# Moving the NF4 scaler transfers of a decoder layer from SyncE's queue to GpSimd

## The chip, the cores and the metric

The kernel runs on one core of one Trainium2 chip. The core has five engines: TensorE (PE in the profile, its weight loads PEld), VectorE (DVE), ScalarE (ACT), GpSimd (POOL) and SyncE (SP), and 16 DMA engines which all of them share. SyncE, ScalarE and GpSimd can issue transfers. Each engine runs its own program in order and meets the others through semaphores. The metric is the device time of one execution in microseconds.

## What is computed

The reference is one decoder layer with batch B = 4, S = 512 tokens and D = 512, post-norm. The work around the change prepares the weights of its third part.

```python
x = layernorm(x + self_attn(x))            # 16 heads of 32, 8 key/value heads, rope; the mask comes to 0 everywhere
x = layernorm(x + cross_attn(x, ctx))      # 16 heads, causal, keys and values from a latent of 128
w1, w2, w3 = nf4_roundtrip(weight1), nf4_roundtrip(weight2), nf4_roundtrip(weight3)   # each 512 x 1408
x = layernorm(x + (silu(x @ w1.T) * (x @ w2.T)) @ w3.T)

def nf4_roundtrip(w):
    blocks = w.reshape(-1, 64)
    scalers = max(abs(blocks), axis=1)               # 11264 for each of the three weights
    centred = (scalers - mean(scalers)).reshape(-1, 64)
    qf = 256 / (2 * max(abs(centred), axis=1))
    q = clip(round(centred * qf[:, None]), -128, 127)
    deq = q / qf[:, None] + mean(scalers)            # the scalers after a second quantisation
    return NF4[nearest(blocks / scalers)] * deq      # 16 levels
```

The scalers are thus needed in two layouts. By rows of the weight, one finds the maxima of 64 and later multiplies. In flat order, 64 neighbours share one factor `qf`.

## The kernel before, in words

**Steps.** Attention runs over 8 batches: b = 0 to 3 are the self attention of the four sequences, b = 4 to 7 the cross attention. Each has 8 steps p = 0 to 7, one pair of heads each; a step (b, p) takes some ten to twenty us. Each engine's program is written out by hand as a loop over (b, p). What is made for batch b + 1 is spread over the steps of batch b.

**A step on TensorE.** `scores` of the step (four units, in two halves), `maxima` of the pair two steps ahead (four units t = 0 to 3, which VectorE reduces at L1643), `weigh` (probabilities times values, L1038) of the pair before and of this one, and between them projections for the next batch. Two pairs of banks of the accumulation memory take turns in a fixed order, `ring_order`. `scores` also needs the row of maxima of its own pair: `turn_maxima` (L999) transposes it, ScalarE copies it (L1396) and issues a small transfer into the stack (L1400).

**Stacks.** For each pair SyncE loads a stack of Q and K parts, six transfers (`load_stacks`, L489 and L497): four high parts and then two low parts. For pairs 0 to 3 of batch 1 they wait for `hi_ok` and `lo_ok` of the unit k0. `maxima(1, 0, 0)`, the first instruction of TensorE that reads stack (1, 0), stands in step (0, 6) behind the first two `scores`.

**GpSimd in batch 0.** It rotates the raw Q and K of batch 1 (`rotate`, L769 to L774) and splits them into high and low halves (`split_turned`, L757 and L759). Both are called by `turn_next`. In step p it splits what was made in p - 1 and rotates what is made in p. Unit k0 is split, and q1 rotated, in step (0, 4). It also divides the attention by its sums (`weighed`, L786 to L790), forms the low half of X (`lo_of_x`, L725, with the next `load_x`, L699), and turns the FFN weights, piece by piece, into weight over scaler: `load_piece` (one transfer at L736, two at L738), `divide` (L742), `store_piece` (L746). There are 24 pieces of 704 columns, and `PIECES_BY_STEP` says how many are done in each step. Two pieces feed four rounds (`load_rows4`, L510, and `rounding` on TensorE), the first in step (1, 1).

**The scalers.** VectorE finds the block maxima until (0, 4) and writes them by rows into `scaln` (L1735). SyncE stores them flat in DRAM: `scalers_flat`, L543, with runs of 8 or 22 elements of two bytes, 16 or 44 bytes. It reads them back as `sc`, 88 partitions of 128 elements for each weight: `scalers_in`, L547. VectorE takes the mean and centres them at the end of (0, 5) (L1748 to L1757). In (0, 6) it quantises (`scales_of_scalers` and `quantise_scalers`, L1761 to L1779) and signals `dq_ok`. SyncE stores this (`quantised_flat`, L552) and in the next step reads it back by rows (`quantised_in`, L558). In (0, 7) VectorE reorders the three weights (`order_dequantised`, L1784), and in (1, 0) TensorE transposes them (`turn_scalers`, L1163), which waits for `dqf_ok`. SyncE then writes them out (L614) and repeats them by rows for the rounds.

The lines of SyncE's program that order this against the stacks are:

```python
if fresh:
    load_stacks(*nxt)
if (b, p) == (0, 4):
    scalers_flat()
```

## Time and profile before

| | |
|---|---|
| median of 3 runs | 1130.01 us (1128.36 to 1130.62) |
| the profiled execution | 1128.36 us |
| its span, first to last instruction | 1126.6 us |
| mean granted clock of TensorE | 0.98 |
| TensorE busy | 1033.4 us, 92% |
| VectorE busy | 756.3 us, 67% |
| ScalarE busy | 471.4 us, 42% |
| GpSimd busy | 446.7 us, 40% |

The times of an instruction in the profile run from the start of the span; a timeline row gives start and length in us, the engine and line, output and inputs, how many instructions were merged (x3), and in brackets how long the engine stood idle before it and for whom. An engine that issues a transfer is not counted as busy with it. A line's own view gives the shortest, median and longest length in ns and from issue to landing in us. The FFN comes last, behind the 64 steps.

### The profile page before, as it was taken

The numbers are of one execution on the slowest core, as the hardware profiler recorded it, in microseconds if no ns is written. First come the engines' busy times: TensorE is split into PE (matmuls) and PEld (weight loads), VectorE is DVE, ScalarE is ACT, GpSimd is POOL, SyncE is SP. The second block draws the span as 40 slices with busy tenths as digits, with TensorE's granted clock in tenths as the row PEclk, the third lists the DMA queues.
The fourth block names the chain that finished last, engine by engine and source line by source line (L and its number), as shares of the span: only waits on it lengthen the run. The fifth ranks groups of instructions, "written<-read, shape, count | busy, mean of one in ns | idle before, by whom it ended". The sixth has DMA issues, their size and how long they took to land.

```text
span 1126.6 us, 17522 instructions
## 1 busy us (share of the span) xinstructions
PE 1033.4 (92%) x6280; PEld 668.2 (59%) x6280; DVE 756.3 (67%) x1569; ACT 471.4 (42%) x578; POOL 446.7 (40%) x481
## 2 busy tenths in 40 slices
PE   8899899998999898998988899888979999999995
PEld 7445455555555444565555556555636888888884
DVE  7678659666966588559776876886754636364535
ACT  3343444654564465546664554566432212112110
POOL 3438675975696663123262332333358200000000
PEclk9899999999999999999999999999989999999998
DMA  6731577386636774645765485667344302011021
GB/s 231 217 86 30 133 198 196 95 239 184 201 81 167 195 209 96 162 99 150 204 153 114 124 206 119 152 161 168 98 141 136 103 1 95 18 38 38 1 75 38
DMA packets 91241, 145.16 MB, mean 129 GB/s; under 512 B 22506, under 2 KB 39154, under 8 KB 90898
## 3 DMA queue, kind: packets, MB, share of 16 engines
q1 hardware_dynamic: 80482, 112.17, 38.2%
q0 software_dynamic: 9360, 31.07, 9.7%
q8 instruction: 51, 0.84, 0.3%
q10 hardware_dynamic: 1312, 0.79, 0.2%
q14 instruction: 36, 0.29, 0.1%
HBM read 78.09 MB, written 23.73 MB: 90 GB/s over the span
## 4 chain that ended last, share of the span: by engine, by line
PE 66%; DVE 20%; DMA 4%; issue 4%; POOL 3%; ACT 3%; ACTq 0%; DVEq 0%; SPq 0%; POOLq 0%
PE att_pv L1038 12%; PE att_scores L975 7%; PE att_scores L1284 7%; PE att_pv L1284 7%; PE att_scores_T L1314 7%; PE att_scores_T L959 6%; PE att_scores_T L961 5%; PE att_scores_T L960 5%; PE att_scores_T L1011 4%; DVE att_mx L1643 4%; PE att_scores_T L1156 2%; DVE att_scores L1638 2%; DVE att_nf_zone L1798 2%; DMA att_nf_home<-nf_reciprocals 1%; DVE att_x_lo L1576 1%
## 5 line engine op out<-in xcount | busy, mean ns | idle before, releaser
L1451 ACT ACTIVATE att_probs<-att_scores_T 128x1024 f32<-128x1024 f32 (+2 forms) x256 | 218.4, 885 | 182.9 <-PE att_scores_T L1011 180.3
L1038 PE MATMUL att_pv<-att_probs,att_v 128*32 128x512 f32 (+3 forms) x1024 | 215.6, 537 | 5.8 <-POOL att_probs L822 5.5
L1038 PE MATMUL att_pv<-att_probs,att_ones 128*32 128x512 f32 (+3 forms) x1024 | 215.5, 537 | 0.0
L1643 DVE TENSOR_REDUCE att_mx<-att_scores 128x2 f32<-128x1024 f32 x124 | 151.5, 1222 | 85.8 <-PE att_scores L975 84.9
L975 PE MATMUL att_scores<-att_k_stack,att_q_stack 96*128 96x256 f32 (+1 forms) x504 | 166.4, 403 | 41.0 <-DVE att_mx L1643 22.6
L1011 PE MATMUL att_scores_T<-att_q_stack,att_k_stack 97*128 97x512 f32 (+2 forms) x512 | 141.2, 386 | 6.7 <-ACT att_v L1357 2.1
L1638 DVE CUSTOM_DVE_ANT_0 att_scores<-att_scores,att_cmask 128x128 f32<-128x128 f32 (+3 forms) x256 | 120.5, 509 | 38.9 <-PE att_scores L975 38.5
L975 PEld LDWEIGHTS att_scores<-att_k_stack,att_q_stack 96*128 96x128 f32 x504 | 87.3, 192 | 91.9 <-DVE att_mx L1638 34.3
L822 POOL TENSOR_SCALAR_AFFINE_SELECT att_probs<-att_probs 128x256 f32<-128x256 f32 x128 | 60.3, 471 | 184.5 <-ACT att_probs L1451 181.3
L1011 PEld LDWEIGHTS att_scores_T<-att_q_stack,att_k_stack 97*128 97x128 f32 x512 | 86.9, 193 | 50.2 <-issue 18.3
L1537 ACT ACTIVATE att_probs<-att_scores 128x512 f32<-128x512 f32 x44 | 26.3, 598 | 207.9 <-PE att_scores L1284 207.9
L1038 PEld LDWEIGHTS att_pv<-att_probs,att_v 128*32 128x32 f32 x1024 | 48.2, 111 | 104.6 <-issue 79.2
L1947 DVE TENSOR_TENSOR att_probs<-att_probs,att_pv 128x512 f32<-128x512 f32 x44 | 30.2, 687 | 109.5 <-PE att_pv L1284 109.5
L786 POOL TENSOR_TENSOR att_pv_raw<-att_pv_raw,att_sums_turned 128x512 f32<-128x512 f32 x32 | 40.9, 1279 | 79.7 <-DVE att_sums_turned L1661 63.5
L959 PE MATMUL att_scores_T<-att_x_hi,att_w_hi 128*128 128x512 f32 x144 | 58.2, 404 | 4.4 <-ACT att_probs L1451 4.4
L959 PE MATMUL att_scores_T<-att_w_hi,att_o_hi 128*128 128x512 f32 x128 | 51.9, 405 | 6.5 <-ACT att_probs L1451 3.5
L961 PE MATMUL att_scores_T<-att_x_hi,att_w_lo 128*128 128x512 f32 x144 | 56.4, 392 | 0.0
L960 PE MATMUL att_scores_T<-att_x_lo,att_w_hi 128*128 128x512 f32 x144 | 56.4, 392 | 0.0
L1429 ACT ACTIVATE att_nf_zone<-att_probs,att_nf_limits 128x1408 bf16<-128x1408 bf16 x28 | 41.0, 1465 | 35.4 <-DMA att_probs<-nf_x 35.4
L961 PE MATMUL att_scores_T<-att_w_hi,att_o_lo 128*128 128x512 f32 x128 | 50.5, 395 | 0.0
L960 PE MATMUL att_scores_T<-att_w_lo,att_o_hi 128*128 128x512 f32 x128 | 50.5, 394 | 0.0
L1389 ACT ACTIVATE att_raw<-att_scores_T 128x1024 f32<-128x1024 f32 x35 | 35.8, 1024 | 31.1 <-PE att_scores_T L961 31.1
(264 smaller groups left out, 2110.0 us busy)
## 6 DMA issues: line engine op xcount, KB each, us to landing
att_q_stack<-att_q_hi SPq DMA_DIRECT2D x128, 128.0 KB, 3.2
att_probs<-nf_x SPq DMA_DIRECT2D x28, 352.0 KB, 3.6
att_nf_home<-nf_reciprocals POOLq DMA_DIRECT2D x48, 176.0 KB, 5.0
att_q_stack<-att_q_lo SPq DMA_DIRECT2D x64, 128.0 KB, 3.6
att_k_stack<-att_k_hi SPq DMA_DIRECT2D x64, 128.0 KB, 3.4
att_nf_home<-nf_x SPq DMA_DIRECT2D x20, 352.0 KB, 3.7
w_nf<-att_nf_zone SPq DMA_DIRECT2D x192, 22.0 KB, 2.8
att_k_stack<-att_k_hi SPq DMA_DIRECT2D x64, 64.0 KB, 3.9
```

The costliest lines, as they stand in the source:

```text
L822: pool.affine_select(out=v, in_=v, compare_op=ALU.is_ge, fill=0.0, base=0, pattern=[[0, 2], [1, P]], channel_multiplier=-1).then_inc(kept, 1)
L959: T.matmul(out, a_hi, b_hi, start=start, stop=False)
L960: T.matmul(out, a_hi, b_lo, start=False, stop=False)
L961: return T.matmul(out, a_lo, b_hi, start=False, stop=stop)
L975: last = T.matmul(sco[:, r, 0:width], qst[0:96, s, r, P * t:P * t + P], kst[0:96, r if crossed(b) else 0, s, 0:width], start=True, stop=True)
L1011: last = T.matmul(bank[:, at:at + S - q0], kst[0:97, r if crossed(b) else 0, s, P * t:P * t + P], qst[0:97, s, r, q0:S], start=True, stop= ...
L1038: last = T.matmul(pv[HD * j:HD * j + HD, sums, q0:S], lhs, pr[:, at:at + S - q0], start=(t == 0), stop=(t == TT - 1))
L1284: last = T.matmul(bank, ffn_weight(w, f, kt), x[:, kt, :], start=kt == 0 and i == 0, stop=kt == KT - 1 and i == 1)
L1314: last = T.matmul(fpy[:, t, :], h[:, g % 2, P * t:P * t + P], ffn_rows(f), start=f == 0 and i == 0, stop=f == FT - 1 and i == 1)
L1451: A.activation(probs_of(b, r)[:, 1024 * h:1024 * h + w], bank[:, 0:w], ACT.Exp, scale=SCALE).then_inc(st_free, 1)
L1638: V.tensor_tensor_reduce(out=sco[:, r, 0:width], in0=sco[:, r, 0:width], in1=cmask[:, S - width:S], scale=1.0, scalar=NEG, op0=ALU.add, op ...
L1643: V.tensor_reduce(mx[:, p % 2, :].rearrange("p (r t) -> p r t", r=2)[:, :, t], sco[:, :, :], AX.X, ALU.max).then_inc(sc_free, 1)
```

## The change

The four transfers of the scalers leave SyncE's program and enter GpSimd's, together with the waits between them. The first two stand in step (0, 4), behind `weighed(1)` and ahead of `turn_next`. The other two stand in step (0, 7), behind `lo_of_x` and `load_x` and ahead of the pieces. VectorE quantises at the end of (0, 6) instead of ahead of its `maxima(1, 0, 2)`, and reorders the dequantised scalers in (1, 0) instead of (0, 7). One piece of the weights moves from (0, 7) to (3, 1). The computation and the layouts stay as they are.

```diff
-PIECES_BY_STEP = [(0, 0, 0, 0, 0, 0, 1, 2), (1, 2, 1, 1, 0, 1, 1, 2), (1, 2, 1, 0, 0, 1, 1, 2), (1, 1, 1, 1, 0, 0, 0, 0)]
+PIECES_BY_STEP = [(0, 0, 0, 0, 0, 0, 1, 1), (1, 2, 1, 1, 0, 1, 1, 2), (1, 2, 1, 0, 0, 1, 1, 2), (1, 2, 1, 1, 0, 0, 0, 0)]
@@ SyncE: the four functions and their calls go
-            def scalers_flat():
-                sp.wait_ge(scaln_ok, NW)
-                for w in range(NW):
-                    sp.dma_start(flat_rows(flat, w), by_row(scaln, w)).then_inc(flat_out, 16)
-            def scalers_in():
-                sp.wait_ge(flat_out, 16 * NW)
-                sp.dma_start(sc.rearrange("p (w x) -> p w x", w=NW),
-                             flat.rearrange("w (p x) -> p w x", p=SB)).then_inc(sc_in, 16)
-            def quantised_flat():
-                sp.wait_ge(dq_ok, 1)
-                sp.dma_start(flatq.rearrange("w (p x) -> p w x", p=SB),
-                             dq.rearrange("p (w x) -> p w x", w=NW)).then_inc(flatq_out, 16)
-            def quantised_in():
-                sp.wait_ge(flatq_out, 16)
-                for w in range(NW):
-                    sp.dma_start(by_row(dqn, w), flat_rows(flatq, w)).then_inc(dqn_in, 16)
...
-                    if (b, p) == (0, 4):
-                        scalers_flat()
-                    if (b, p) == (0, 5):
-                        scalers_in()
-                    if (b, p) == (0, 6):
-                        quantised_flat()
-                    if (b, p) == (0, 7):
-                        quantised_in()
@@ GpSimd: in the loop over (b, p), ahead of turn_next
+                    if (b, p) == (0, 4):
+                        pool.wait_ge(scaln_ok, NW)
+                        for w in range(NW):
+                            pool.dma_start(flat_rows(flat, w), by_row(scaln, w)).then_inc(flat_out, 16)
+                        pool.wait_ge(flat_out, 16 * NW)
+                        pool.dma_start(sc.rearrange("p (w x) -> p w x", w=NW),
+                                       flat.rearrange("w (p x) -> p w x", p=SB)).then_inc(sc_in, 16)
+                    if (b, p) == (0, 7):
+                        pool.wait_ge(dq_ok, 1)
+                        pool.dma_start(flatq.rearrange("w (p x) -> p w x", p=SB),
+                                       dq.rearrange("p (w x) -> p w x", w=NW)).then_inc(flatq_out, 16)
+                        pool.wait_ge(flatq_out, 16)
+                        for w in range(NW):
+                            pool.dma_start(by_row(dqn, w), flat_rows(flatq, w)).then_inc(dqn_in, 16)
@@ VectorE
-                    if (b, p) == (0, 6):
-                        scales_of_scalers()
-                        quantise_scalers()
...
-                    if (b, p) == (0, 7):
+                    if (b, p) == (1, 0):
                         order_dequantised()
...
                     if (b, p) == (0, 5):
                         mean_of_scalers()
                         centre_scalers()
+                    if (b, p) == (0, 6):
+                        scales_of_scalers()
+                        quantise_scalers()
```

## Rows read from the trace of the kernel before

**Rows 1.** The page's first part: busy us (share of the span) of each engine.

```profile
PE 1033.4 (92%) x6280; PEld 668.2 (59%) x6280; DVE 756.3 (67%) x1569; ACT 471.4 (42%) x578; POOL 446.7 (40%) x481
```

**Rows 2.** Timeline of PE, 106 to 124 us: start, length, line, idle before.

```profile
117.55 0.70 PE L975 MATMUL att_scores<-att_k_stack,att_q_stack 96*128 96x512 f32 x2 [0.48 <-DVE att_mx L1643]
...
122.19 0.73 PE L975 MATMUL att_scores<-att_k_stack,att_q_stack 96*128 96x512 f32 x2 [1.88 <-DVE att_mx L1643]
```

**Rows 3.** Timeline of POOL, 98 to 125 us.

```profile
107.83 1.03 POOL L757 CAST att_k_hi<-att_turned 128x1024 fp32r<-128x1024 f32 x1
...
108.95 2.39 POOL L759 TENSOR_TENSOR att_k_lo<-att_turned,att_k_hi 128x1024 fp32r<-128x1024 f32 x1
```

**Rows 4.** Timeline of SP's queue, 98 to 172 us.

```profile
113.11 0.59 SPq L489 DMA_DIRECT2D att_q_stack<-att_q_lo  x1
...
113.75 0.60 SPq L497 DMA_DIRECT2D att_k_stack<-att_k_lo  x1
...
128.59 0.30 SPq L552 DMA_DIRECT2D nf_scalers_q<-att_nf_zone  x1
```

**Rows 5.** Single lines: L543, L497 from 112 to 120 us, L558.

```profile
L543 SPq DMA_DIRECT2D nf_scalers<-att_nf_zone x3: 383/641/688, 102.9 to 104.0; - x3
DMA to landing us min/median/max: 4.9/7.1/7.6
...
L497 SPq DMA_DIRECT2D att_k_stack<-att_k_hi x4: 584/598/812, 111.6 to 117.0; - x4
DMA to landing us min/median/max: 2.3/2.4/2.6
...
L558 SPq DMA_DIRECT2D att_nf_zone<-nf_scalers_q x3: 589/697/970, 133.3 to 134.6; - x3
DMA to landing us min/median/max: 2.6/2.8/3.1
```

**Rows 6.** Single line L736, an issue by POOL.

```profile
L736 POOL DMA_DIRECT2D att_c_in<-w_t x12: 537/542/590, 122.6 to 401.8; - x12
```

**Rows 7.** Timeline of DVE, 115 to 145 us, the end of step (0, 5).

```profile
117.32 1.52 DVE L1748 TENSOR_SCALAR att_nf_zone<-att_nf_zone 128x3 bf16<-128x3 f32 x1
...
120.45 0.55 DVE L1757 TENSOR_REDUCE att_nf_zone<-att_nf_zone 88x6 bf16<-88x384 bf16 x1
```

**Rows 8.** Busy time by stretches; last three columns: granted clock, DMA share, GB/s.

```profile
57.00:60.00 3.00, 1.29 (x5) 0.59 (x4) 1.62 (x2) 2.26 (x3) 3.00 (x2) 1.00 0.74 246
60.00:63.00 3.00, 3.00 (x18) 0.56 (x16) 1.23 (x1) 0.49 (x1) 3.00 (x2) 0.61 0.49 127
63.00:66.00 3.00, 3.00 (x18) 1.60 (x18) 0.65 (x1) 1.58 (x2) 0.74 (x2) 0.83 0.43 63
```

**Rows 9.** Timeline of DVE, 115 to 145 us, steps (0, 6) and (0, 7).

```profile
125.40 0.19 DVE L1761 RECIPROCAL att_nf_zone<-att_nf_zone 88x6 f32<-88x6 bf16 x1
...
128.48 1.22 DVE L1643 TENSOR_REDUCE att_mx<-att_scores 128x2 f32<-128x1024 f32 x1
...
131.74 1.23 DVE L1643 TENSOR_REDUCE att_mx<-att_scores 128x2 f32<-128x1024 f32 x1 [1.43 <-PE att_scores L975]
...
134.33 1.23 DVE L1643 TENSOR_REDUCE att_mx<-att_scores 128x2 f32<-128x1024 f32 x1 [1.36 <-PE att_scores L975]
...
140.04 0.46 DVE L1784 CAST att_nf_zone<-att_nf_zone 128x88 f32<-128x88 bf16 x3
```

**Rows 10.** Timeline of PE, 130 to 152 us.

```profile
136.11 0.71 PE L975 MATMUL att_scores<-att_k_stack,att_q_stack 96*128 96x512 f32 x2
...
142.92 1.20 PE L1011 MATMUL att_scores_T<-att_q_stack,att_k_stack 97*128 97x512 f32 x4 [1.54 <-DMA att_q_stack<-att_m_rows]
...
150.95 0.53 PE L1163 MATMUL att_scores_T<-att_ident,att_nf_zone 128*88 128x128 f32 x3
```

**Rows 11.** Timeline of POOL, 125 to 172 us.

```profile
143.03 0.74 POOL L699 DMA_DIRECT2D att_x_in<-xt  x1 [0.30 <-POOL att_x_lo L725]
```

**Rows 12.** Timeline of POOL, 400 to 420 us.

```profile
411.96 1.28 POOL L786 TENSOR_TENSOR att_pv_raw<-att_pv_raw,att_sums_turned 128x512 f32<-128x512 f32 x1 [8.61 <-DVE att_sums_turned L1661]
```

More of the change, by code:

```diff
@@ L531, in scaler_rows @@
                                  dq_dram[h, CHUNK * lo:CHUNK * hi].rearrange("(g c) -> g c", c=CW)[:, None, :].broadcast_to([4 * (hi - lo), 32, CW])).then_inc(dqr_out[i], 16)
-            def flat_rows(t, w):
-                return t[w].rearrange("(t p j) -> p t j", p=P, j=J[w])
-            def by_row(t, w):
-                return t[:, SB * w:SB * w + SB].rearrange("p (t j) -> p t j", j=J[w])
-            def scalers_flat():
-                sp.wait_ge(scaln_ok, NW)
-                for w in range(NW):
-                    sp.dma_start(flat_rows(flat, w), by_row(scaln, w)).then_inc(flat_out, 16)
-            def scalers_in():
-                sp.wait_ge(flat_out, 16 * NW)
-                sp.dma_start(sc.rearrange("p (w x) -> p w x", w=NW),
-                             flat.rearrange("w (p x) -> p w x", p=SB)).then_inc(sc_in, 16)
-            def quantised_flat():
-                sp.wait_ge(dq_ok, 1)
-                sp.dma_start(flatq.rearrange("w (p x) -> p w x", p=SB),
-                             dq.rearrange("p (w x) -> p w x", w=NW)).then_inc(flatq_out, 16)
-            def quantised_in():
-                sp.wait_ge(flatq_out, 16)
-                for w in range(NW):
-                    sp.dma_start(by_row(dqn, w), flat_rows(flatq, w)).then_inc(dqn_in, 16)
             def store(b, part=0, parts=1):
@@ L725, in lo_of_x, with flat_rows, by_row @@
                 pool.tensor_tensor(xl[:, v, :], xin[:, :, :], xh[:, v, :].bitcast(F32), ALU.subtract).then_inc(x_lo, 1)
+            def flat_rows(t, w):
+                return t[w].rearrange("(t p j) -> p t j", p=P, j=J[w])
+            def by_row(t, w):
+                return t[:, SB * w:SB * w + SB].rearrange("p (t j) -> p t j", j=J[w])
             def load_piece(i):
```

## The prediction

> **What bounds the kernel now.** I read four kinds of view in turn. The page's first part shows TensorE busy for 92% of the span [rows 1]. So a microsecond counts only when TensorE stands still in it. The timeline of TensorE over the edited steps shows how seldom that is. It waits 0.48 and 1.88 us for VectorE at the start and in the middle of step (0, 6) [rows 2], and 1.54 us at 142.92 for the row of maxima that opens step (1, 0) [rows 10]. The timelines of GpSimd and of the SP queue show what must be ready when TensorE arrives. The transfers and their landings come from the single lines, and the granted clock from the view by stretches. No edited instruction is long in itself; the question is who waits behind it.
>
> **First part: the scalers go out and come back from GpSimd in (0, 4).** SyncE issues three stores, a wait and one load today. The stores start between 102.9 and 104.0 us and land 4.9 to 7.6 us after issue [rows 5], and SyncE has nothing else to do meanwhile. GpSimd executes in order and would issue the same four transfers after `weighed(1)`, at 107.8, and wait for the three stores before the load. Behind that wait stands `turn_next`: the rounding of k0 of batch 1 into halves, which begins at 107.83 and whose second half ends at 108.95 + 2.39 = 111.34 [rows 3]. Behind that stand the rotation of q1, its halves, the first reciprocals and `weighed(2)`.
>
> The block's length D. From first issue to last landing the three stores took at least 7.6 us (if the first was the slow one) and at most 8.7 (104.0 + 7.6 - 102.9) [rows 5]. I take 8.2. The load of `sc` adds its issue, and waking adds something: an issue on GpSimd costs 0.54 us for 128 runs of memory [rows 6] and 0.74 for 256 [rows 11]. With 264 runs that is 0.75; with some 0.5 for three wake-ups, D is 9.5 us. Low end: three issues of 0.54, the shortest landing of 4.9 after the last, and 0.6: D = 6.6. High end: w1 and w2 are 1408 runs of 16 bytes each, w3 is 512 runs. The two issues differ by 0.2 us per 128 runs, an upper bound on a price per run, which makes 2.5, 2.5 and 1.1 us of issue; with 4.9 after the last store's start (1.1 before the end of its issue) and 1.2 for the load, D = 11.1. I stay near the middle, because the landings come from this very transfer.
>
> The Trainium skill (DMA: Bandwidth & Descriptors, "Latency and other measured facts") gives about 1 us to the first byte from GpSimd and about 0.6 from SyncE or ScalarE. By it D would be some 0.8 longer, an estimate for two hops; the sum does not use it. The same page ("Issuing engines are not separate DMA queues") says that all issuers share the 16 DMA engines, so that another issuer only saves issue time. By that rule the stores land no sooner from GpSimd.
>
> Who feels D? SyncE's loads of stack (1, 0) wait for both halves of k0. Their last two, the low parts, start at 113.11 and 113.75 [rows 4], and a K load then lands in 2.4 us [rows 5], at 116.15. TensorE's `maxima(1, 0, 0)` needs them at 117.55 - 0.48 = 117.07 [rows 2]. The low half may therefore be late by 113.11 - 111.34 = 1.77 us in SyncE's queue and by 0.92 in the landing, together 2.7. TensorE stops for D - 2.7 = **6.8 us** (3.9 to 8.4). It issues in order, so the weighing, the V projection and the later scores are stopped too. VectorE and ScalarE have nothing to run ahead on.
>
> What comes back. VectorE's mean and centring of the scalers now take from 117.32 to 121.0 [rows 7], one instruction of three columns lasting 1.52 us, and that is why TensorE waits 1.88 us at 122.19. In the changed kernel `sc` lands about 2.8 us after an issue near 117, and VectorE finishes by 122, while TensorE still stands until about 124. So **-1.9**.
>
> The clock. After a stretch in which TensorE was busy for only 1.29 of 3 us, the granted clock read 0.61 and 0.83 in the next two [rows 8]. That is between the levels of 1.2 and 2.4 GHz, and with TensorE busy throughout it cost 3 x 0.39 + 3 x 0.17 = **1.7 us** once. The stop is longer than that pause, so I charge it once (0 to 2.5).
>
> **Second part: VectorE's ten quantising instructions move behind the last maxima of (0, 6).** They take 125.40 to 128.5 [rows 9], 3.1 us, covered there by the V projection on TensorE. Behind `maxima(1, 0, 3)`, which ends at 131.74 + 1.23 = 133.0 [rows 9], they reach to 136.1, so the reduction that starts at 134.33 ends at 137.4 and not 135.6. TensorE wants its bank at 136.11 [rows 10]: a loss of 1.3. Against it, `dqn`'s small loads leave the time in which the row of maxima is in flight, and the wait of 1.54 goes. TensorE reaches (1, 0) at 142.7 instead of 142.92: **-0.2** (-1.5 to +1.3).
>
> **Third part: the quantised scalers go out and back from GpSimd in (0, 7).** Times here are those of the profile before, since GpSimd waits in this step for ScalarE's `x_hi`, which moves with TensorE. After `lo_of_x` it issues `load_x` at 143.03 for 0.74 [rows 11]. With the 1.1 us by which the moved quantising delays that step, the block begins at 144.9. `dq_ok` is given long before. One store (0.75 of issue; it landed within the 4.7 us between the store at 128.59 [rows 4] and the loads at 133.3 [rows 5]; I take 3) is done at 148.6. Three loads follow: their last starts 1.1 later at best and lands 2.8 later [rows 5], 152.5; VectorE's three copies take 0.46 [rows 9]. TensorE's transposes want them at 150.95 [rows 10]. The stop is 2.1 us at best. With the store at 4.7, the 5.0 us before the last start from the price per run, and a landing of 3.1, it is 8. I take **4.0**, nearer the low end, because 256 runs cost only 0.2 us more than 128. A pause half as long as the first gets half the clock's price, **0.9** (0 to 1.7). Before the change the three loads were in at 140.04 with some 11 us to spare; all of that goes.
>
> What is at nothing: SyncE's freed queue, since no load of TensorE's waited for it here (only the row of maxima at 142.92 did, and it is ScalarE's). One piece moves from (0, 7) to (3, 1), 1.5 us of GpSimd and three loads and a store; in (3, 1) it has the 8.61 us that GpSimd idles before 411.96 [rows 12] as cover, and no round needs it sooner. Without that cover `weighed` would be late by at most about 2 us. Piece 1 is stored later, and SyncE's first command of (1, 1), the rows of round 0, waits for it ahead of the dequantised scalers. That has the second stop as cover; uncovered it costs up to a landing of 3.1.
>
> **Sum.** 6.8 - 1.9 + 1.7 - 0.2 + 4.0 + 0.9 = +11.3 us. The profiled execution took 1128.36 (span 1126.6), 1.65 under the median of 1130.01. It becomes 1139.7, in a median 1141. The low ends give 3.9 - 1.9 - 1.5 + 2.1 = +2.6; the high ends 8.4 - 1.9 + 2.5 + 1.3 + 8 + 1.7 = +20.
>
> **Rivals.** *Only the first stop.* GpSimd's transfers of (0, 7) are in by 150.95. For it: the same loads landed in 2.8 us. Against it: the chain of one store and three loads has 6 us, and the sum above needs 8. Then 6.8 - 1.9 + 1.7 - 0.2 = +6.4, 1136.
>
> *Issue by runs on GpSimd is dear.* The trace holds no GpSimd transfer of 16-byte runs. At the high ends of both blocks +20, 1150; at twice that price per run, 11 us more, 1161. For it: GpSimd's issue grew with the runs. Against it: SyncE issued them in 0.38 to 0.69 us each [rows 5].
>
> *Faster: the block in (0, 4) costs less than it gives back.* Only GpSimd's wait decides. If D is below 2.7 us the k0 halves are still in time; TensorE then keeps 1.9 from VectorE's smoother run and the 1.5 at 142.92, and the time is 1126.6. The point of balance without a second stop is D = 4.8. For it: GpSimd's own queue is empty there. Against it: no landing of these stores was under 4.9.
>
> *No change that can be told.* D near 6 with no cold clock and a second stop of 2 make +3 or less, 1131 to 1132.
>
> **Chances.** What can be told from no change is 0.2%, 2.3 us. Both stops: 0.46. Only the first: 0.20. The dear issue: 0.16. No change: 0.10. Faster: 0.08. The slower cases hold 0.82. The range reaches from 1131, the low ends, to 1151, the high ones; beyond it lie the faster case, some of no change, and the dearest issue. The forecast alone has 1136 to 1148.
>
> **What would show it.** GpSimd's timeline: after `weighed(1)` three issues, 8 to 9 us of standing, one issue, and k0's first half at about 117 instead of 107.83. TensorE's: a wait near 7 us ahead of `maxima(1, 0, 0)` on a stack load, a lower clock right after it, no wait of 1.88 behind it, no wait of 1.54 at (1, 0), and a second wait of about 4 us ahead of the transposes of the dequantised scalers. Behind (1, 1) the two kernels should run in parallel. The forecast is wrong if the small stores land far sooner from GpSimd, or if the issue of 16-byte runs takes GpSimd several microseconds each.

## The result and the profile after

| | before | after |
|---|---|---|
| median of 4 runs | 1130.32 us (1128.36 to 1136.76) | 1149.86 us (1145.50 to 1151.33) |
| span of the profiled execution | 1126.6 us | 1149.8 us |
| granted clock, mean | 0.980 | 0.972 |

The changed kernel takes 1.0157 times as long, with a 95% interval of 1.0124 to 1.0192. That is 17.7 us more; the two medians of the table differ by 19.5. The prediction was 1141 us in a range of 1131 to 1151. Its sign was right. The time lies inside the range but at its upper edge, and outside the 1136 to 1148 that the prediction gave its main case alone. The sum behind the forecast held some 9 us too little.

The page of the changed kernel starts like [rows 1]; further down it counts the DMA packets, in all and by queue (q1 serves SyncE and ScalarE, q0 GpSimd).

```profile
PE 1041.4 (91%) x6280; PEld 668.8 (58%) x6280; DVE 757.9 (66%) x1569; ACT 471.0 (41%) x578; POOL 454.0 (39%) x489
...
DMA packets 84291, 145.16 MB, mean 126 GB/s; under 512 B 15416, under 2 KB 32160, under 8 KB 83948
...
q1 hardware_dynamic: 73180, 111.90, 37.3%
q0 software_dynamic: 9712, 31.34, 9.7%
```

TensorE's busy time grew by 8.0 us although its 6280 matmuls are the same. So a good part of the loss is not standing still: the same work ran at a lower clock. The rest shows in the idle times. Between 60 and 220 us TensorE's gaps sum to 18.9 us, against 8.3 before. GpSimd's busy time grew by 7.3 us and 8 instructions. These are its eight issues, 7.66 us in all in the rows below: other than the introduction says of issues in general, an issue by GpSimd is counted as busy.

GpSimd's timeline over the two new blocks answers to [rows 3, 11]:

```profile
107.90 2.99 POOL L850 DMA_DIRECT2D nf_scalers<-att_nf_zone  x3
118.59 0.84 POOL L852 DMA_DIRECT2D att_nf_zone<-nf_scalers  x1 [7.70 <-DMA nf_scalers<-att_nf_zone]
119.43 1.05 POOL L728 CAST att_k_hi<-att_turned 128x1024 fp32r<-128x1024 f32 x1
...
155.84 0.85 POOL L856 DMA_DIRECT2D nf_scalers_q<-att_nf_zone  x1
159.66 2.98 POOL L860 DMA_DIRECT2D att_nf_zone<-nf_scalers_q  x3 [2.97 <-DMA nf_scalers_q<-att_nf_zone]
```

The three stores begin at 107.90, where k0's first half began at 107.83 before. GpSimd issues for 2.99 us, stands 7.70 us for the landing, issues the load for 0.84 us and rounds k0 only at 119.43. The block is 11.5 us long. The second block, 155.84 to 162.64, has 0.85 us of issue, 2.97 of standing and 2.98 of issue.

The two groups of three issues, line by line, answer to the first and third groups of [rows 5]:

```profile
L850 POOL DMA_DIRECT2D nf_scalers<-att_nf_zone x3: 782/1079/1137, 107.9 to 110.1; - x3
...
DMA to landing us min/median/max: 5.9/6.7/8.2
...
L860 POOL DMA_DIRECT2D att_nf_zone<-nf_scalers_q x3: 776/1076/1129, 159.7 to 161.9; - x3
...
DMA to landing us min/median/max: 3.4/3.7/5.3
```

TensorE's timeline answers to [rows 2, 10]:

```profile
118.00 1.44 PE L996 MATMUL att_scores_T<-att_q_stack,att_k_stack 97*128 97x512 f32 x4 [1.81 <-DMA att_q_stack<-att_m_rows]
126.40 1.22 PE L960 MATMUL att_scores<-att_k_stack,att_q_stack 96*128 96x512 f32 x2 [6.96 <-DMA att_k_stack<-att_k_lo]
...
131.15 1.20 PE L960 MATMUL att_scores<-att_k_stack,att_q_stack 96*128 96x512 f32 x2
...
148.26 0.73 PE L960 MATMUL att_scores<-att_k_stack,att_q_stack 96*128 96x512 f32 x2 [2.37 <-DVE att_mx L1628]
...
156.05 1.20 PE L996 MATMUL att_scores_T<-att_q_stack,att_k_stack 97*128 97x512 f32 x4
...
168.83 0.53 PE L1148 MATMUL att_scores_T<-att_ident,att_nf_zone 128*88 128x128 f32 x3 [4.04 <-DVE att_nf_zone L1769]
```

There are four waits that were not there before. The first, 1.81 us, is for the row of maxima of the pair of (0, 6), a transfer of ScalarE that was issued at 111.49, while the small stores were in flight. The second, 6.96 us, is for the low part of K of stack (1, 0). The third, 2.37 us, is for VectorE in the middle of (0, 7). The fourth, 4.04 us, is for the reordered scalers at the transposes. The waits of 1.88 and 1.54 us of the kernel before are gone: at 131.15 and 156.05 nothing stands in brackets.

VectorE's timeline answers to [rows 7, 9]. L1733 is the same instruction as L1748 before; L1740, L1754 and L1764 are three instructions of the same form and size, with two inputs of 88x384. The last row is from the kernel before: L1769 there is L1754 here.

```profile
117.37 0.16 DVE L1733 TENSOR_SCALAR att_nf_zone<-att_nf_zone 128x3 bf16<-128x3 f32 x1
...
121.14 2.17 DVE L1740 TENSOR_TENSOR att_nf_zone<-att_nf_zone 88x384 bf16<-88x384 bf16 x1 [3.40 <-DMA att_nf_zone<-nf_scalers]
...
143.47 1.63 DVE L1754 TENSOR_TENSOR att_nf_zone<-att_nf_zone 88x384 bf16<-88x384 bf16 x1
...
146.51 0.55 DVE L1764 TENSOR_TENSOR att_nf_zone<-att_nf_zone 88x384 bf16<-88x384 bf16 x1
...
167.19 1.58 DVE L1769 CAST att_nf_zone<-att_nf_zone 128x88 f32<-128x88 bf16 x3 [2.00 <-DMA att_nf_zone<-nf_scalers_q]
...
126.05 0.56 DVE L1769 TENSOR_TENSOR att_nf_zone<-att_nf_zone 88x384 bf16<-88x384 bf16 x1
```

The stretches behind the three stops (columns as in [rows 8]) show the granted clock between its two levels and at the lower one, 1.2 GHz (0.50):

```profile
126.00:129.00 3.00, 2.60 (x10) 0.90 (x14) 1.23 (x1) 0.00 (x0) 2.92 (x2) 0.50 0.69 159
129.00:132.00 3.00, 3.00 (x15) 0.98 (x8) 0.00 (x0) 0.47 (x2) 2.76 (x3) 0.50 0.44 125
132.00:135.00 3.00, 3.00 (x19) 1.61 (x18) 2.34 (x4) 2.64 (x3) 3.00 (x3) 0.93 0.14 31
148.00:151.00 3.00, 2.61 (x8) 1.55 (x8) 1.43 (x2) 1.50 (x2) 0.00 (x0) 0.75 0.26 91
151.00:154.00 3.00, 3.00 (x14) 0.60 (x16) 1.23 (x1) 1.38 (x2) 1.54 (x1) 0.50 0.56 131
154.00:157.00 3.00, 3.00 (x14) 1.53 (x6) 0.71 (x1) 0.16 (x1) 2.39 (x3) 0.61 0.81 175
170.00:173.00 3.00, 3.00 (x10) 1.24 (x12) 1.62 (x2) 1.94 (x2) 1.75 (x3) 0.50 0.45 133
173.00:176.00 3.00, 3.00 (x18) 0.48 (x10) 0.68 (x1) 0.00 (x0) 2.01 (x4) 0.50 0.61 158
176.00:179.00 3.00, 3.00 (x16) 1.58 (x15) 1.23 (x1) 1.71 (x3) 0.00 (x0) 0.87 0.95 308
```

**Where the microseconds arose.** Each step has one row of `turn_maxima` on TensorE. How much later that row starts than before gives the loss up to that point. In (0, 6) it started at 110.84 before and 0.04 us later after. The waits include the short ones of 0.39 to 0.48 us for VectorE that both kernels have at other places of these steps.

| row of step | start before | later by | waits since the row above, net | left for the clock |
|---|---|---|---|---|
| (1, 0) | 136.08 | 9.54 | 1.81 + 6.96 - 0.48 - 1.88 = 6.41 | 3.1 |
| (1, 1) | 146.37 | 13.78 | 2.37 + 0.41 - 0.39 - 1.54 = 0.85 | 3.4 |
| (1, 2) | 155.84 | 20.08 | 4.04 + 0.39 - 0.39 - 0.48 = 3.56 | 2.7 |

The last column agrees with TensorE's busy time between the same rows, which grew by 3.1, 3.3 and 2.7 us, and with the stretches above: 3 x 0.50 + 3 x 0.50 + 3 x 0.07 = 3.2 us behind the first stop, 3 x 0.25 + 3 x 0.50 + 3 x 0.39 = 3.4 behind the second, and 3 x 0.50 + 3 x 0.50 + 3 x 0.13 = 3.4 behind the third, part of it after the row's start. Behind (1, 2) the distance stays between 19.2 and 20.3 us until (3, 2). It then wanders to 28.8 at (5, 1) and back to 21.7 at (7, 7): the clock falls for some us, and TensorE waits longer, at other places in every execution. Between 20 and 1120 us the profiled executions of this study lost from 20 to 38 us to a lowered clock (the kernel before 20, the changed one 29), and the kernel before took between 1126.6 and 1141.7 us in 29 runs on one chip. How much the distance grows from the row of (0, 6) to that of (1, 2), called the local loss below, is therefore used beside the times: 20.0 us here. It is read from one execution of each kernel. In e4 and e10, whose instructions in these steps are those of the kernel before, it is -0.3 and -0.8 us, so a difference of less than 1 us says nothing. It is not the loss of the whole time either: where the two differ (e5, e9), the text says so.

### The profile page after: what moved, and what is told of

Read it like the earlier page. It is cut to its first block, busy times and chain, and to the rows that moved or that the text cites. A ratio compares the mean times of both kernels' runs of the same rounds, so it can differ in the third digit from the quotient of the medians.

```text
span 1149.8 us, 17522 instructions
## 1 busy us (share of the span) xinstructions
PE 1041.4 (91%) x6280; PEld 668.8 (58%) x6280; DVE 757.9 (66%) x1569; ACT 471.0 (41%) x578; POOL 454.0 (39%) x489
## 2 busy tenths in 40 slices
DMA packets 84291, 145.16 MB, mean 126 GB/s; under 512 B 15416, under 2 KB 32160, under 8 KB 83948
## 4 chain that ended last, share of the span: by engine, by line
PE 65%; DVE 19%; DMA 5%; issue 4%; POOL 3%; ACT 3%; SPq 0%; ACTq 0%; DVEq 0%; POOLq 0%
PE att_pv L1023 12%; PE att_scores L960 7%; PE att_scores L1269 7%; PE att_pv L1269 7%; PE att_scores_T L1299 7%; PE att_scores_T L944 6%; PE att_scores_T L946 5%; PE att_scores_T L945 5%; PE att_scores_T L996 4%; DVE att_mx L1628 3%; PE att_scores_T L1141 2%; DVE att_scores L1623 2%; DVE att_nf_zone L1783 2%; DMA att_nf_home<-nf_reciprocals 1%; DVE att_x_lo L1561 1%
## 5 line engine op out<-in xcount | busy, mean ns | idle before, releaser
L1023 PE MATMUL att_pv<-att_probs,att_v 128*32 128x512 f32 (+3 forms) x1024 | 220.9, 548 | 3.7 <-POOL att_probs L793 3.5
L1023 PE MATMUL att_pv<-att_probs,att_ones 128*32 128x512 f32 (+3 forms) x1024 | 220.8, 548 | 0.0
L1628 DVE TENSOR_REDUCE att_mx<-att_scores 128x2 f32<-128x1024 f32 x124 | 151.5, 1222 | 102.3 <-PE att_scores L960 101.5
```

Of the source, the lines that this page charges most:

```text
L1023: last = T.matmul(pv[HD * j:HD * j + HD, sums, q0:S], lhs, pr[:, at:at + S - q0], start=(t == 0), stop=(t == TT - 1))
L1628: V.tensor_reduce(mx[:, p % 2, :].rearrange("p (r t) -> p r t", r=2)[:, :, t], sco[:, :, :], AX.X, ALU.max).then_inc(sc_free, 1)
```

## The experiments

The ratios are to the kernel before, timed on the same chip in the same session. Line numbers in the rows are those of each kernel.

**e1: the first pair alone.** The kernel before with the first two transfers on GpSimd, exactly as in the change, and everything else left.

```diff
@@ SyncE
-                    if (b, p) == (0, 4):
-                        scalers_flat()
-                    if (b, p) == (0, 5):
-                        scalers_in()
@@ GpSimd, ahead of turn_next
+                    if (b, p) == (0, 4):
+                        pool.wait_ge(scaln_ok, NW)
+                        for w in range(NW):
+                            pool.dma_start(flat_rows(flat, w), by_row(scaln, w)).then_inc(flat_out, 16)
+                        pool.wait_ge(flat_out, 16 * NW)
+                        pool.dma_start(sc.rearrange("p (w x) -> p w x", w=NW),
+                                       flat.rearrange("w (p x) -> p w x", p=SB)).then_inc(sc_in, 16)
```

> The kernel before with the first two transfers of the scalers alone on GpSimd, in (0, 4). Theory (GpSimd's wait stops the halves of k0 and so TensorE): in (0, 5) to (0, 6) TensorE waits about 1.8 us for the row of maxima and about 7 us for stack (1, 0), runs at half clock behind it, and gets back 1.9 us at the wait that follows. The shift of TensorE at the row of maxima (1, 0) is 9.5 us and stays to the end: 1139 to 1141 us, ratio 1.008 to 1.010, about half of the whole loss. Rival (the second pair carries the loss, the first is absorbed): ratio below 1.004.

Measured: 1141.65 us, ratio 1.0087 (1.0054 to 1.0119), local loss 8.0 us. TensorE's two first waits are there, the second shorter than expected (5.74 us, not 7); the others of the changed kernel are not:

```profile
117.35 0.80 PE L1020 MATMUL att_scores_T<-att_q_stack,att_k_stack 97*128 97x512 f32 x1 [1.83 <-DMA att_q_stack<-att_m_rows]
...
125.17 0.80 PE L984 MATMUL att_scores<-att_k_stack,att_q_stack 96*128 96x512 f32 x1 [5.74 <-DMA att_k_stack<-att_k_lo]
```

The first pair costs its stop by itself, and the stop does not need the other edits.

**e2: everything but the first pair.** SyncE keeps the first two transfers; quantising late, the second pair on GpSimd, the reordering in (1, 0) and the moved piece are in.

```diff
@@ SyncE
-                    if (b, p) == (0, 6):
-                        quantised_flat()
-                    if (b, p) == (0, 7):
-                        quantised_in()
@@ GpSimd: the block of (0, 7) as in the change; VectorE and PIECES_BY_STEP as in the change
```

> The kernel before with the other part alone: quantising at the end of (0, 6), the last two transfers on GpSimd in (0, 7), reordering in (1, 0), one piece moved. Theory (both pairs cost by themselves, the sums add): a wait of about 2 us for VectorE in (0, 7), one of about 4 us ahead of the transposes, half clock behind each; the shift is 9 to 10.5 us, 1139 to 1141 us, ratio 1.008 to 1.010. Rival (the second stop is a late effect of the first, as GpSimd is behind by 11 us): ratio below 1.004.

Measured: 1137.56 us, ratio 1.0073 (1.0045 to 1.0100), local loss 11.4 us. TensorE waits where the changed kernel waits for the third and fourth time:

```profile
138.46 0.79 PE L984 MATMUL att_scores<-att_k_stack,att_q_stack 96*128 96x512 f32 x1 [2.37 <-DVE att_mx L1652]
...
160.44 0.44 PE L1172 MATMUL att_scores_T<-att_ident,att_nf_zone 128*88 128x128 f32 x1 [5.76 <-DVE att_nf_zone L1793]
```

The stop at the transposes is longer than the 4 us expected. The local losses of e1 and e2 add up to 19.4 us where the whole change has 20.0, and the ratios, 0.87% and 0.73%, to the 1.57% of the whole. So the second stop is no late effect of the first. Which half is the dearer is open: by the local loss it is the second, by the median the first, with intervals that overlap.

**e3: VectorE's moves alone.** All transfers stay on SyncE.

```diff
@@ VectorE
-                    if (b, p) == (0, 6):
-                        scales_of_scalers()
-                        quantise_scalers()
...
-                    if (b, p) == (0, 7):
+                    if (b, p) == (1, 0):
                         order_dequantised()
@@ behind the last maxima
+                    if (b, p) == (0, 6):
+                        scales_of_scalers()
+                        quantise_scalers()
```

> The kernel before with only VectorE's instructions moved: quantising at the end of (0, 6), reordering in (1, 0); all transfers stay with SyncE. Theory (the wait of 2.4 us in (0, 7) comes from VectorE's order, not from the transfers): the same wait of about 2 us for the reduction in (0, 7), and as SyncE's loads still fly beside the row of maxima, a wait of 1 to 2 us at (1, 0); no wait ahead of the transposes. 1131 to 1133 us, ratio 1.001 to 1.003. Rival (quantising late is free without GpSimd's transfers): ratio 0.999 to 1.000 and no such wait.

Measured: 1139.40 us, ratio 1.0093 (1.0057 to 1.0128), local loss 6.8 us. TensorE's waits:

```profile
137.78 0.50 PE L975 MATMUL att_scores<-att_k_stack,att_q_stack 96*128 96x512 f32 x1 [2.37 <-DVE att_mx L1643]
...
156.62 0.51 PE L1011 MATMUL att_scores_T<-att_q_stack,att_k_stack 97*128 97x512 f32 x1 [1.57 <-DMA att_q_stack<-att_m_rows]
```

The two waits came as expected, in place and in size. The price did not: a ratio of 1.001 to 1.003 was expected. TensorE stands 3.2 us longer between the rows of (1, 0) and (1, 2), and its busy time there is 3.5 us longer, at a mean clock of 0.87 where the kernel before had 1.00. The expectation had left the clock out. The 2.37 us are there without any transfer of GpSimd's, and the row of maxima that waited 1.54 us at the start of (1, 0) now waits 1.57 us a step later.

**e4: the moved piece alone.**

```diff
-PIECES_BY_STEP = [(0, 0, 0, 0, 0, 0, 1, 2), ..., (1, 1, 1, 1, 0, 0, 0, 0)]
+PIECES_BY_STEP = [(0, 0, 0, 0, 0, 0, 1, 1), ..., (1, 2, 1, 1, 0, 0, 0, 0)]
```

> The kernel before with one piece of the weights moved from (0, 7) to (3, 1) and nothing else. Theory (covered in both places): no change, ratio 0.999 to 1.001. Rival (the piece in (3, 1) holds up GpSimd ahead of the attention's division and costs the 4 us that the changed kernel lost between steps (3, 3) and (3, 5)): a shift of 3 to 4 us there, ratio 1.003.

Measured: 1133.35 us, ratio 1.0012 (0.9988 to 1.0036), local loss -0.3 us. The distance to the kernel before is 0.0 us at (3, 1) too, where the piece went. It costs nothing that can be told. In the next steps the distance moves by up to 3 us, but it does so without the piece as well: e10 loses 3.3 us from (3, 2) to (3, 3). So what the changed kernel loses behind (3, 2) can't be put down to the piece.

**e5: the stores back on SyncE, the wait and the load on GpSimd.** The changed kernel otherwise.

```diff
@@ SyncE
+                    if (b, p) == (0, 4):
+                        sp.wait_ge(scaln_ok, NW)
+                        for w in range(NW):
+                            sp.dma_start(flat_rows(flat, w), by_row(scaln, w)).then_inc(flat_out, 16)
@@ GpSimd
-                        pool.wait_ge(scaln_ok, NW)
-                        for w in range(NW):
-                            pool.dma_start(flat_rows(flat, w), by_row(scaln, w)).then_inc(flat_out, 16)
```

> The changed kernel with the three stores of the first pair back on SyncE, issued as before from 102.9 us; GpSimd still waits for them behind weighed(1) and issues the load. Theory (what counts is how long GpSimd stands, whoever issues): the stores land by 110.5 to 111.6, GpSimd stands 3 to 4 us and k0 is split about 4 us late instead of 11.5; beyond the slack of 2.7 us TensorE stops for 1 to 3 us, and the row of maxima of (0, 6) is in time. The first part costs 0 to 2 us instead of 9.5, the second stays: 1139 to 1142 us, ratio to before 1.008 to 1.010. Rival (a transfer issued by GpSimd is what delays the others): the stop stays near 7 us, ratio 1.015.

Measured: 1139.55 us, ratio 1.0045 (1.0015 to 1.0075), where 1.008 to 1.010 was expected. The local loss is 10.9 us, of which 0.8 arise up to (1, 0). The interval of the whole time, 2 to 8 us, lies below the local loss; in the profiled execution the distance shrinks again by 4 us from (1, 2) to (3, 3), and why is open. SyncE issued the stores from 101.78, and GpSimd's wait shrinks from 7.70 to 3.52 us:

```profile
110.25 0.85 POOL L859 DMA_DIRECT2D att_nf_zone<-nf_scalers  x1 [3.52 <-DMA nf_scalers<-att_nf_zone]
111.10 1.05 POOL L738 CAST att_k_hi<-att_turned 128x1024 fp32r<-128x1024 f32 x1
```

k0 is 3.3 us later than in [rows 3] instead of 11.6, and 4.4 against TensorE, which is 1.2 us early in this execution. Less the slack of 2.7 that leaves 1.7 us. TensorE's first stop becomes

```profile
118.14 0.50 PE L967 MATMUL att_scores<-att_k_stack,att_q_stack 96*128 96x512 f32 x1 [2.23 <-DMA att_k_stack<-att_k_lo]
```

which is 1.75 us more than the 0.48 of before, and there is no wait for a row of maxima. The stretches behind it:

```profile
118.00:121.00 3.00, 2.79 (x19) 0.80 (x19) 2.96 (x3) 0.03 (x1) 2.92 (x2) 1.00 0.68 156
121.00:124.00 3.00, 2.21 (x14) 1.21 (x14) 2.18 (x3) 2.12 (x4) 2.76 (x3) 1.00 0.35 112
```

A stop of 2.23 us left the clock at its full level here. What made the first half of the change dear is thus how long GpSimd stands between a late issue and the landing. The stores land in 4.5 to 7.1 us from SyncE and in 5.9 to 8.2 from GpSimd, so the queue saves nothing; issuing six us earlier does.

**e6: GpSimd's wait behind `turn_next`.** The changed kernel with the wait and the load moved down, the stores left in place.

```diff
@@ GpSimd: from ahead of turn_next to behind it
-                        pool.wait_ge(flat_out, 16 * NW)
-                        pool.dma_start(sc..., flat...).then_inc(sc_in, 16)
...
+                    if (b, p) == (0, 4):
+                        pool.wait_ge(flat_out, 16 * NW)
+                        pool.dma_start(sc..., flat...).then_inc(sc_in, 16)
```

> The changed kernel with GpSimd's wait and the load of the first pair behind turn_next of (0, 4), the stores still ahead of it. Theory (the stop is the wait ahead of k0's halves): GpSimd is late only by its three issues, 3 us; stack (1, 0) comes at most 0.5 us late. The load goes out near 122 and VectorE's centring, which stands ahead of maxima(1, 0, 0), waits for it until about 124, so TensorE stops 2 to 4 us for VectorE ahead of its next maxima. 1142 to 1145 us, ratio 1.010 to 1.013. Rival (the small stores in flight stop SyncE's stack loads anyway): a stop of 6 us or more for the stack, ratio 1.015.

Measured: 1145.84 us, ratio 1.0118 (1.0077 to 1.0159), local loss 20.4 us; up to (1, 0) it is 9.0 against 9.5 in the changed kernel. The stop has only changed hands, within what was expected:

```profile
119.36 0.59 PE L961 MATMUL att_scores<-att_k_stack,att_q_stack 96*128 96x512 f32 x1 [0.76 <-DMA att_k_stack<-att_k_lo]
...
127.62 0.80 PE L961 MATMUL att_scores<-att_k_stack,att_q_stack 96*128 96x512 f32 x1 [3.85 <-DVE att_mx L1629]
```

k0 is late only by the three issues, 3 us, and TensorE waits only 0.76 us for the stack. But `sc` is asked for at 121.09, VectorE stands for it ahead of the centring, and TensorE stands 3.85 us for its next maxima. With the row of maxima (2.26 us) TensorE stands 4.5 us longer than before up to (1, 0), and its busy time is 4.5 us longer by the clock: 9.0, nearly the old sum. In neither of the two places is the wait free: ahead of `turn_next` k0 is late, behind it `sc` is.

**e7: TensorE kept busy through the first stop.** The changed kernel with 24 products of the identity with itself ahead of the wait for stack (1, 0). Their output is overwritten by the maxima that follow.

```diff
+                if (b, p, t) == (1, 0, 0):
+                    pe.wait_ge(sc_free, unit_of(b, p, t))
+                    for i in range(24):
+                        T.matmul(sco[:, i % 2, 0:P], ident[:, :], ident[:, :], start=True, stop=True)
```

> The changed kernel with 24 products of the identity in TensorE's program ahead of the wait for stack (1, 0), into a bank that the maxima overwrite. Nothing else is changed; they stand in the time of the first stop. Theory (2.5 to 3 us of the first stop's price are the lower clock behind it): the granted clock stays at 1.0 in 126 to 135 us, the shift at the row of maxima (1, 0) falls from 9.5 to about 7 us, ratio 1.012 to 1.014. Rival (the slower products behind the stop have another cause, such as the transfers in flight): the clock reads 1.0 but the shift stays 9.5, ratio 1.016.

Measured: 1147.11 us, ratio 1.0108 (1.0068 to 1.0148), local loss 17.7 us; up to (1, 0) it is 6.3 against 9.5. The products fill 5.5 us of the stop and 1.44 are left. The stretches that ran at 0.50 in the changed kernel:

```profile
126.00:129.00 3.00, 3.00 (x25) 1.25 (x15) 1.71 (x3) 1.89 (x3) 2.84 (x2) 1.00 0.62 158
129.00:132.00 3.00, 3.00 (x29) 2.58 (x22) 0.91 (x3) 1.09 (x2) 2.92 (x3) 1.00 0.43 91
```

Nearly the same stop, no lowered clock, 3.2 us less. Of these, 0.5 are not the clock's: counted from the row of (0, 6), the stack came 0.5 us sooner here, as GpSimd stood 7.13 us and not 7.70. The other 2.7 are the clock's price behind the first stop; the prediction had 1.7. The rival, that the slower products have another cause, is out. (It is no way to repair the kernel: the stop stays.)

**e8: the kernel before, with its two waits taken apart.** The mean and the centring go into (0, 6); the quantised scalers come back in (1, 0) through SyncE and are reordered there.

```diff
@@ SyncE
-                    if (b, p) == (0, 7):
+                    if (b, p) == (1, 0):
                         quantised_in()
@@ VectorE
                     if (b, p) == (0, 6):
+                        mean_of_scalers()
+                        centre_scalers()
                         scales_of_scalers()
                         quantise_scalers()
...
-                    if (b, p) == (0, 7):
+                    if (b, p) == (1, 0):
                         order_dequantised()
...
-                    if (b, p) == (0, 5):
-                        mean_of_scalers()
-                        centre_scalers()
```

> A version of the kernel before for speed: all transfers stay with SyncE; the loads of the quantised scalers go out in (1, 0) behind the stack, VectorE reorders in (1, 0), and the mean and the centring move from the end of (0, 5) to (0, 6), ahead of quantising, behind maxima(1, 0, 1). Theory (the two waits of 1.88 and 1.54 us come from VectorE's place for the centring and from the small loads beside the row of maxima): both go, no new wait over 1 us, 1126.5 to 1127.5 us in the median, ratio 0.996 to 0.998. Rival (the seven instructions more in (0, 6) hold up maxima(1, 0, 2) and the waits only move): ratio 0.999 to 1.002.

Measured: 1130.96 us, ratio 0.9989 (0.9957 to 1.0020), where 0.996 to 0.998 was expected: not to be told from no change. In the trace the waits of 1.88 and 1.54 us are gone, a shorter one is new,

```profile
148.67 0.31 PE L1163 MATMUL att_scores_T<-att_ident,att_nf_zone 128*88 128x128 f32 x1 [0.81 <-DVE att_nf_zone L1784]
```

and the local loss is -2.0 us (e10 has -0.8 without these edits), of which 1.2 stay behind (1, 4). A gain of 0.1% lies below what these runs can tell.

**e9: e2 with quantising in its old place.**

```diff
@@ VectorE, against e2
+                    if (b, p) == (0, 6):
+                        scales_of_scalers()
+                        quantise_scalers()
...
-                    if (b, p) == (0, 6):
-                        scales_of_scalers()
-                        quantise_scalers()
```

> The kernel with the second part alone (e2) with VectorE's quantising back in its old place ahead of maxima(1, 0, 2) in (0, 6). The last two transfers stay on GpSimd in (0, 7) and the reordering in (1, 0). Theory (the second part is two stops, one of VectorE's order and one of GpSimd's chain): the wait of 2.4 us in (0, 7) and the low clock behind it go; the wait ahead of the transposes stays at 4 to 6 us. TensorE's shift at the row of maxima (1, 2) is 6 to 8 us instead of 11.3, the median 1134 to 1138 us, ratio 1.004 to 1.006. Rival (GpSimd's chain starts with ScalarE's x_hi and only moves with it, so TensorE waits the longer ahead of the transposes for the time it won): shift 10 to 11 us, ratio 1.007.

Measured: 1136.81 us, ratio 1.0027 (1.0001 to 1.0053), less than the 1.004 to 1.006 expected; local loss 8.0 us against 11.4 in e2. The interval of the whole, 0 to 6 us, again lies below the local loss. The wait of 2.37 is gone, and (1, 1) is reached 1.1 us earlier than before the change. The stop at the transposes is longer instead:

```profile
155.94 0.44 PE L1172 MATMUL att_scores_T<-att_ident,att_nf_zone 128*88 128x128 f32 x1 [6.86 <-DVE att_nf_zone L1793]
```

So late quantising adds 3.4 us to what the second block costs. It costs more than that where the block is absent (6.8 us in e3, with the reordering in (1, 0)), since a late TensorE stands less at the transposes. And with TensorE on time, the second block makes it stand for 6.86 us and not for 4.04.

**e10: TensorE kept busy where the kernel before first falls to the lower clock.** Six products of the identity ahead of `maxima(0, 1, 2)` and of `maxima(0, 1, 3)`, overwritten later.

```diff
+                if (b, p) == (0, 1) and t >= 2:
+                    bank = bank_for(("exp", 0, 0, 0))
+                    for i in range(6):
+                        T.matmul(bank[:, 512 * (i % 2):512 * (i % 2) + P], ident[:, :], ident[:, :], start=True, stop=True)
```

> The kernel before with six products of the identity ahead of maxima(0, 1, 2) and of maxima(0, 1, 3), where TensorE stands 1.32 us each for VectorE at 35.8 and 37.9 us, into the bank that the next scores overwrite. Theory (such pauses cost more by the clock behind them than by themselves; at 40 to 51 us it reads 0.5 to 0.6 and costs some 5 us): the clock stays at 1.0 up to about 43 us, TensorE is 2.5 to 5 us early from the row of maxima (0, 4) on, ratio 0.9955 to 0.998. Rival (the clock falls anyway, by the wait of 1.1 us at 42.7 or for another reason): no shift over 1 us, ratio 0.999 to 1.002.

Measured: 1132.16 us, ratio 0.9994 (0.9969 to 1.0018): the rival's figures, not the theory's. The clock did stay up, 6 us longer,

```profile
36.00:39.00 3.00, 3.00 (x25) 2.74 (x24) 2.18 (x2) 2.32 (x3) 0.00 (x0) 1.00 1.08 203
39.00:42.00 3.00, 2.52 (x12) 1.51 (x10) 1.42 (x2) 1.51 (x2) 0.00 (x0) 1.00 1.09 254
42.00:45.00 3.00, 1.79 (x8) 1.05 (x6) 2.87 (x5) 0.91 (x3) 0.00 (x0) 1.00 1.02 432
45.00:48.00 3.00, 2.30 (x11) 0.90 (x14) 2.93 (x5) 2.54 (x3) 0.41 (x1) 0.60 0.95 391
```

where the kernel before had 0.69, 0.50 and 0.50 from 39 to 48 us. Yet the row of (0, 4) starts only 1.0 us earlier than before, as it does in e3 and e5 without any products. TensorE is busy for only 1.8 to 2.5 of each 3 us there. Between 39 and 48 us it stands 2.4 us for VectorE, against 1.3 in the kernel before: what the higher clock gives goes in part into longer waits.

**e11: e8 and e10 together.**

```diff
@@ the edits of e8 and of e10
```

> Both versions for speed together: transfers and VectorE's work as in e8, and the products of e10. Theory (the gains add: e8 had TensorE 2 us early at (1, 2) and e10 2.5 to 5): 4.5 to 7 us early at (1, 2), ratio 0.993 to 0.997. Rival (what is won by (1, 2) is lost to the clock in the cross attention, where it dips at other places in every execution): ratio within 0.002 of 1.

Measured: 1129.69 us, ratio 0.9973 (0.9948 to 0.9999), local loss -2.0 us on top of 2.0 us gained ahead of (0, 6), 4 us where 4.5 to 7 were expected. This is the fastest version of the study, 0.3% below the kernel before, with an interval that ends just under 1.

## Why the prediction was right, and where it was not

**Right: the places.** The stop ahead of `maxima(1, 0, 0)` on a stack load, the end of the waits of 1.88 and 1.54 us, and the stop at the transposes all came where they were named. So did the sign, and that the two kernels then run in parallel, up to the clock. The moved piece is worth nothing that can be told (e4); SyncE's freed queue was not tried alone.

| term | predicted | found | from |
|---|---|---|---|
| first stop | 6.8 | 8.8 - 0.5 | 1.81 + 6.96, less the 0.48 of before |
| give-back | -1.9 | -1.9 | no wait at 131.15 |
| clock | 1.7 | 3.1 | table above; 2.7 in e7 |
| second part | -0.2 | 4.2 | 0.85 and 3.4 of clock |
| second stop | 4.0 | 4.0 - 0.5 | 168.83, less a wait of 0.48 that is gone |
| clock | 0.9 | 2.7 | table above |
| sum | 11.3 | 20.0 | |

**First stop: the rule held, D did not.** The rule was "D - 2.7". D came out as 11.5, above the high end of 11.1, and 11.5 - 2.7 = 8.8 is the sum of the two waits, 1.81 + 6.96 = 8.77. The 1.81 us for the row of maxima were not foreseen, but they lie inside the stop and add nothing to it. The term of D that failed is "from first issue to last landing", set at 8.2 us; from 107.90 to the load's issue at 118.59 it was 10.7, waking included. The last store began 2.2 us after the first (110.1), on SyncE 1.1. And the slowest landing was the last store's, 110.1 + 8.2 = 118.3; the middle value lay between giving it to the first and to the last, and the high end had put the shortest landing, 4.9, behind the last. The 0.5 us for three wake-ups had no row behind them; from that landing to the load's issue it was 0.3. The sum also forgot to take off the 0.48 us that TensorE waited there anyway.

**The dear issue: wrong.** The rival's price of 0.2 us for 128 runs would have made 2.5 us for 1408 runs. The issues took 0.78 us at the least and 1.14 at the most. From 0.74 us for 256 runs [rows 11] to 1.14 for 1408 the growth is 0.04 us for 128. The rival's time, 1150, was met, for other reasons: that is chance and does not speak for it.

**Second part: the failed step.** The prediction moved the quantising instructions (it counts ten, the trace has eight) at their old length of 3.1 us [rows 9]. In their new place they took from 142.42 to 147.06, 4.6 us. The one at 143.47 took 1.63 us where it had taken 0.56, and L1748 at 142.63 took 0.59 where it had taken 0.17. GpSimd was at work beside both; from 143.15 to 144.69 it divided a piece of the weights. The prediction allowed a delay of 1.3 us and set 1.5 against it. The delay was 2.37, and the clock fell behind it, which it had charged to the two other stops alone. e3 has the same 2.37 us without GpSimd's transfers, and e9, with quantising back in its place, has neither that wait nor a lowered clock up to (1, 1): its local loss is 3.4 us smaller than e2's.

**Second stop: the number is right, its working is not.** From the start of the block to the transposes the prediction had 154.95 - 144.9 = 10.1 us. It took 168.83 - 155.84 = 13.0. The store's 3.8 us were met. But the three loads' issues took 2.98, their landings up to 5.3 and not 2.8, and VectorE's three copies 1.58 and not 0.46, again beside an instruction of GpSimd's. That is 4.8 us more than the best case of 8.2 us that the prediction worked out, and its 4.0 held 1.9 us above that case: 2.9 us too little. TensorE, for its part, came to the transposes 13.8 us later than before (164.79 against 150.95), while the block began only 10.9 later than set; that is 2.9 us too, from the second part and its clock. The two errors cancelled. In e9, where the second part's loss is away, the stop is 6.86 us.

**The clock: charged twice, paid three times.** Each of the three stops in the changed kernel (8.8, 2.4 and 4.0 us) was followed by three stretches of 3 us below the full level, one or two of them at 0.50. One earlier dip [rows 8] was taken as the price, and it was the smallest of them. In e7 products that compute nothing, put into the stop, kept the clock at 1.00 behind it. The Trainium skill (TensorE: Matmul & The Clock Gate, "What's actually happening") says "the default state is throttled, and activity releases the throttle"; the trace of e7 agrees. e5 shows that not every stop of that size costs the clock: it has 2.23 us, and 1.00 behind.

**Not settled.** Why the row of maxima is 1.8 us late in the changed kernel was not separated: it is late when GpSimd issues the small stores (1.81, 1.83, 1.77 and 2.26 us in four kernels) and in time in e5, where SyncE issued them 7 to 9 us ahead of it. The late issue also brings two sets of small stores together. SyncE stores the reciprocals of the scalers in this step, first before, then after:

```profile
107.82 2.04 SPq L606 DMA_DIRECT2D nf_reciprocals<-att_nf_zone  x3
...
107.88 2.03 SPq L579 DMA_DIRECT2D nf_reciprocals<-att_nf_zone  x3
```

Before, and in e5, the scalers had 4.9 us ahead of these; in the changed kernel both go out at once, at 107.88 and 107.90. That the row shares the DMA engines with them fits, and so may the longer landing of the scalers. Neither was tried apart from the change of queue.

## What to carry to other kernels

A chain "store, wait, load" belongs on an engine that has nothing to do, and has to be issued as early as its data allow. Put into the program of a working engine it costs issue, landing and issue in full, less the slack of the one product behind it that is needed first, and moving it within that program only changes who waits (e6). Count an instruction that is moved at its length beside its new neighbours, and charge every stop of the engine that sets the end with the clock behind it. That clock cost mostly 2 to 3.5 us here, 4.5 in e6 with its three waits, and nothing in one case (the stop of 2.23 us in e5).

## What the runs showed of the hardware beyond this

- Some instructions of VectorE are two to nine times as long beside one of GpSimd, and others are not: the reductions L1628 took 1.21 to 1.23 us throughout, and the reduction L1742 took 0.55 beside GpSimd's L740. The 128x3 one took 1.52 us while GpSimd rotated [rows 7] and 0.16 at 117.37, while GpSimd only waited. The 88x384 form with two inputs took 2.17, 1.63 and 0.55 us, the first two beside GpSimd's L730 (120.56 to 122.89) and L713. The Trainium skill (SBUF — State Buffer, "Who interferes with whom") says that VectorE and GpSimd share a pair of ports, and that an instruction of VectorE with two inputs in SBUF, the memory of the tiles, contends with one of GpSimd that reads it. The trace agrees in the form with two inputs.
- GpSimd's issue hardly grows with the runs: 0.54 us for 128, 0.74 for 256, 0.84 for 264, 0.78 to 1.14 for 512 to 1408.
- Moved to GpSimd's queue, the small runs nearly vanish from the count of packets: 91241 before and 84291 after, q1 7302 fewer and q0 only 352 more. The small stores' landing is no shorter for it, 5.9 to 8.2 us against 4.9 to 7.6.
- The clock falls at other places from execution to execution, in steps whose code is the same: between the rows of (7, 6) and (7, 7) its mean was 0.71 in the kernel before and 1.00 in the changed one. In 29 runs of the kernel before the mean clock lay between 0.971 and 0.982; the lower ones were mostly the longer runs, but 0.973 is found with 1129.7 and with 1141.7 us.
